# Attention over heads moved from VectorE and GpSimd products to 32x32 TensorE products, with the layout changes on chip

## The chip, the cores and the metric

The kernel runs on the 8 cores of one Trainium2 chip. Each core takes 512 of the 4096 tokens and the whole of the weights; the cores exchange nothing. The metric is the device time of the slowest core in microseconds (us).

## The reference, cut to what matters

```python
x = x + attn(_layernorm(x)); x = x + ffn(_layernorm(x))       # x: 4096 tokens x 256, f32

# attn: per token, 16 heads of 16 numbers attend to each other (no token sees another)
qkv = (x @ W_qkv).reshape(b, s, 3, 16, 16)
scores = einsum('bshd,bsHd->bshH', q, k) / sqrt(16)            # a 16x16 matrix for each token
w = softmax(scores, axis=-1)
attn = einsum('bshH,bsHd->bshd', w, v).reshape(b, s, 256) @ W_out + b_out

# ffn: a router picks 4 of 16 experts; `combine` is 0 for the others
g = silu(x @ W1[e].T) * (x @ W3[e].T) * combine[:, e]          # 16 experts of 176 rows
y = sum over e of g @ W2[e].T;  z = silu(x @ Ws1.T) * (x @ Ws3.T) @ Ws2.T   # shared: 352 rows
return x + y + z
```

## The kernel before

A core has four tiles of 128 tokens, one token to a partition. All experts are computed densely for every token: shared and expert rows are laid end to end (3168 rows) and cut in 7 groups of 512, 512, 512, 512, 512, 384 and 224, so there are 28 ticks `k`, seven to a tile.

Every large product is made as three `fp32r` products: each operand is split into a high part (a rounded copy) and a low part (what the copy leaves), and high by high, high by low and low by high are added in PSUM (`product`, the mm on L1093). The weights come by DMA in 25 loads and are split in 43 pieces of mostly 512 columns: ScalarE writes the high part (L293), and the low part is written by GpSimd (L535), by VectorE (L677, the set `LO_ON_VECTOR`, 12 pieces) or, for the 9 pieces of `LO_ON_TENSOR`, by TensorE (the identity times the piece, minus the identity times the high part, L1209 and L1210) with a copy out by ScalarE (L299). Pieces 0 to 4 are the attention's and the router's weights, each group has five or six more (the last three), and `wait_split` makes TensorE wait for those that it needs.

Per tile the work is: layer norm (`statistics`, `moments`, `variance` and `normalised` on VectorE, the inverse deviation on GpSimd L541), transposes of the tile on TensorE (L1104) and its split (`n1_hi`, `n1_lo`), queries, keys and values (L1093), attention, projection and residual, the second norm, the router (`router`, `router_exp`, then 15 small VectorE steps `routing`), and then the ticks. A tick is: `up` twice (6 products each, for W1 and W3), `silu` on ScalarE, `gated` (the product with h3 and the router's weight; for the ticks of `WEIGHTED_ON_SCALAR` the weights are multiplied in by ScalarE, L353, and VectorE does one product, L880), `g_transposed` (L1181), `g_split` on ScalarE (L371), the low part `g_rest` on VectorE (L891) or, for `GLO_ON_POOL`, a copy by ScalarE (L362) and a subtraction on GpSimd (L595), and `down` (L1198), which adds to one PSUM bank over the seven ticks.

The attention over heads has no TensorE product in tiles 1 to 3. It is an elementwise product of 1024 columns and a sum over 16 neighbours, eight times a tile: four for the scores, four for the outputs. The products are on VectorE (L741) or GpSimd (L574) as `ON_POOL` says, the sums on VectorE (L759). In tile 0 the products are laid out by L252, half of the sums is made by TensorE (L1216, the identity times the product) and the rest by VectorE (L776, L783).

Five engine programs run, each in its own order, written out by hand line by line at the end of its block, and joined by semaphores alone. The order sets where the four attentions lie among the ticks. In TensorE's order `att_transposed(1)` comes after `down(1)`, `att_transposed(2)` after `down(7)` and `att_transposed(3)` after `down(13)`, so the attention of one tile is worked on while TensorE does the ticks of the tile before. PSUM's eight banks are h1 and h3 (two each), gps, y, pa and pb.

Of the kernel before, what the change touches and what calls it, by code (L numbers as in the profile page):

```python
# [19 lines left out]
F32 = mybir.dt.float32  # L20
F32R = mybir.dt.float32r
# [5 lines left out]
P = 128  # L27
# [6 lines left out]
BANK = 512  # L34

# [57 lines left out]
QUAD = 4  # L93
PARTS = HEADS // QUAD
PROD = QUAD * HEADS * HD
ON_POOL = {1: (1, 3, 5, 6, 7), 2: (0, 1, 3, 4, 5, 6), 3: (1, 3, 5, 7)}

GLO_ON_POOL = {4, 5, 6, 7, 8, 9, 10, 11, 13, 14, 15, 17, 18, 21, 22, 23}

WEIGHTED_ON_SCALAR = {0, 1, 2, 3, 4, 6, 8, 9, 10, 11, 12, 14, 16, 21, 25, 27}  # L100

FIRST_REDUCED = 4


def on_pool(t, n):
    return n in ON_POOL.get(t, ())


def products(t, n, pool):

    done = [(u, m) for u in range(1, t + 1) for m in range(2 * PARTS) if (u, m) <= (t, n)]
    return sum(on_pool(u, m) == pool for u, m in done)


def reductions(t, n):

    return FIRST_REDUCED // 2 * (1 + n // PARTS) if t == 0 else FIRST_REDUCED + 2 * PARTS * (t - 1) + n + 1


def buffer_before(t, n):  # L120

    pool = on_pool(t, n)
    for u in range(1, t + 1):
        for m in range(2 * PARTS):
            if on_pool(u, m) == pool and products(u, m, pool) == products(t, n, pool) - 2:
                return reductions(u, m)
    return 0


def build(nc, x, weights, b_out, out):  # L130
    with ExitStack() as ctx:
# [3 lines left out]
        def ps(name):  # L135
            return ctx.enter_context(nc.psum_tensor(name, [P, BANK], F32))

        def sem(name):
            return ctx.enter_context(nc.semaphore(name))


# [5 lines left out]
        neg_ident = sb("neg_ident", [P, P], F32R)  # L147

# [3 lines left out]
        xn = [sb(f"xn{i}", [P, D]) for i in range(2)]  # L152
        nt = [sb(f"nt{i}", [P, 2, KD * P], F32R) for i in range(2)]
        xt = [sb(f"xt{i}", [P, 2, KD * P], F32R) for i in range(2)]
        qk = [sb(f"qk{t}", [P, 2 * D]) for t in range(TILES)]
        vt = [sb(f"vt{t}", [P, D]) for t in range(TILES)]
        prod = [sb(f"prod{i}", [P, PROD]) for i in range(2)]
        pool_prod = [sb(f"pool_prod{i}", [P, PROD]) for i in range(2)]
        score, att = sb("score", [P, D]), sb("att", [P, D])
        top, den, rden = sb("top", [P, HEADS]), sb("den", [P, HEADS]), sb("rden", [P, HEADS])  # L160
        stats, mv = sb("stats", [P, 2 * TILES, 6]), sb("mv", [P, 2 * TILES, 2])
        var, rstd = sb("var", [P, 2 * TILES]), sb("rstd", [P, 2 * TILES])
        neg_half = sb("neg_half", [P, 1])
# [3 lines left out]
        comb = [sb(f"comb{i}", [P, E]) for i in range(2)]  # L167
        hold = sb("hold", [P, 1])

        act_g = sb("act_g", [P, 4 * BANK])  # L170
        act_h = [act_g[:, i * BANK:(i + 1) * BANK] for i in range(2)]
        g = [act_g[:, (2 + i) * BANK:(3 + i) * BANK] for i in range(2)]

        wide_prod = act_g[:, :2 * PROD]
        gt = sb("gt", [P, BANK])
# [3 lines left out]
        assert 2 * BANK <= AT_WO  # L179

        h1, h3 = [ps(f"h1_{i}") for i in range(2)], [ps(f"h3_{i}") for i in range(2)]
        gps, y, pa, pb = ps("gps"), ps("y"), ps("pa"), ps("pb")

        consts, bias_in = sem("consts"), sem("bias_in")
        load_in = [sem(f"load_in{i}") for i in range(LOADS)]
        piece_hi, piece_ps = sem("piece_hi"), sem("piece_ps")
        piece_lo_v, piece_lo_p, piece_lo_a = sem("piece_lo_v"), sem("piece_lo_p"), sem("piece_lo_a")
        first_v, first_p, first_sum = sem("first_v"), sem("first_p"), sem("first_sum")
# [6 lines left out]
        prod_v, prod_p, red_done = sem("prod_v"), sem("prod_p"), sem("red_done")  # L195
        top_done, shifted, exp_done = sem("top_done"), sem("shifted"), sem("exp_done")
        den_done, rden_done, att_done = sem("den_done"), sem("rden_done"), sem("att_done")
# [5 lines left out]
        weighted_done, g_done = sem("weighted_done"), sem("g_done")  # L203
        gt_ps, gt_sb, ghi_done = sem("gt_ps"), sem("gt_sb"), sem("ghi_done")
        glo_v, glo_p = sem("glo_v"), sem("glo_p")
# [20 lines left out]
        def wait_split(eng, until):  # L226

            on_vector, on_tensor = (sum(k in of for k in range(until)) for of in (LO_ON_VECTOR, LO_ON_TENSOR))
            at_least(eng, piece_lo_v, on_vector)
            at_least(eng, piece_lo_a, on_tensor)  # L230
            at_least(eng, piece_lo_p, until - on_vector - on_tensor)

        def piece_bank(k):

            return (gps, y)[sum(j in LO_ON_TENSOR for j in range(k)) % 2]

        def first_part(n, eng):

            i = n % PARTS
            terms = slice(i * 4, (i + 1) * 4)  # L240
            if n < PARTS:
                left = qk[0][:, :D].rearrange("p (a s) -> p a s", s=HD)[:, :, None, terms]
                right = qk[0][:, D:].rearrange("p (b s) -> p b s", s=HD)[:, None, :, terms]
            else:
                left = score[:].rearrange("p (a s) -> p a s", s=HEADS)[:, :, None, terms]
                right = vt[0][:].rearrange("p (b s) -> p b s", s=HEADS)[:, None, :, terms]
            if i < 2:
                to = prod[i][:].rearrange("p (s a b) -> p a b s", s=4, a=HEADS)
            else:
                to = wide_prod.rearrange("p (a b s) -> p a b s", a=HEADS, b=HEADS)[:, :, :, (i - 2) * 4:(i - 1) * 4]  # L250
            shape = [P, HEADS, HEADS, 4]
            return eng.tensor_tensor(to, left.broadcast_to(shape), right.broadcast_to(shape), ALU.mult)  # L252

        def wait_products(eng, t, n):

            at_least(eng, first_v, 2 * PARTS - 2)
            at_least(eng, first_p, 2)
            at_least(eng, prod_v, products(t, n, False))
            at_least(eng, prod_p, products(t, n, True))

        def wait_g_lo(eng, ticks):

            on_pool_too = sum(k in GLO_ON_POOL for k in range(ticks))
            at_least(eng, glo_v, ticks - on_pool_too)
            at_least(eng, glo_p, on_pool_too)
# [21 lines left out]
        def _(act):  # L287
# [7 lines left out]
            def lo_out(k):  # L295

                cols = piece_cols(k)
                act.wait_ge(piece_ps, sum(j in LO_ON_TENSOR for j in range(k + 1)))
                copy(w_lo[:, cols], piece_bank(k)[:, :cols.stop - cols.start], ACT.Copy).then_inc(piece_lo_a, 1)  # L299

# [6 lines left out]
            def queries_keys_out(t):  # L307
                act.wait_ge(qk_ps, t + 1)
                copy(qk[t][:], h1[t % 2][:], ACT.Copy).then_inc(qk_sb, 1)

            def values_out(t):
                act.wait_ge(v_ps, t + 1)
                copy(vt[t][:].rearrange("p (d h) -> p h d", h=HEADS),
                     h3[t % 2][:, :D].rearrange("p (h d) -> p h d", h=HEADS), ACT.Copy).then_inc(v_sb, 1)

            def softmax_exp(t):
                act.wait_ge(shifted, t + 1)
                copy(score[:], score[:], ACT.Exp, scale=float(HD) ** -0.5).then_inc(exp_done, 1)

            def att_hi(t):  # L320
                act.wait_ge(at_ps, t + 1)

                act.wait_ge(v_ps, TILES)
                copy(nt[t % 2][:, 0], pa[:, :D], ACT.Copy).then_inc(at_hi, 1)

            def n2_hi(t):
                act.wait_ge(n_ps[1], t + 1)

                at_least(act, h3_ps, (t - 1) * GROUPS)
                copy(xt[t % 2][:, 0], pa[:, :D], ACT.Copy).then_inc(n_hi[1], 1)  # L330

            def router_exp(t):
                act.wait_ge(gate_ps, t + 1)

                at_least(act, comb_done, t)
                copy(sig[:], pb[:, D:D + E], ACT.Exp, scale=-1.0).then_inc(gate_exp, 1)

            def silu(k):
                n = GROUP_ROWS[k % GROUPS]
                act.wait_ge(h1_ps, k + 1)  # L340

                at_least(act, g_done, k - 1)
                copy(act_h[k % 2][:, :n], h1[k % 2][:, :n], ACT.Silu).then_inc(silu_done, 1)  # L343

            def weighted(k):

                t, grp = divmod(k, GROUPS)
                act.wait_ge(silu_done, k + 1)
                act.wait_ge(comb_done, t + 1)
                for e, c0, c1 in spans(grp):  # L350
                    if e is not None:
                        cols = act_h[k % 2][:, c0:c1]
                        last = copy(cols, cols, ACT.Copy, scale=comb[t % 2][:, e:e + 1])  # L353
                last.then_inc(weighted_done, 1)

            def g_copied(k):

                n, r = CHUNKS[k % GROUPS] * P, CHUNK[k % GROUPS]
# [1059 lines left out]
```

## Time and profile before

| | |
|---|---|
| median of 3 runs | 206.8 us (206.6 to 206.82) |
| span of the profiled execution, slowest core (core 5) | 210.5 us |
| the eight spans | 199.2 to 210.5 us |
| core 2, the longest of the die with the higher clock | 203.8 us |
| TensorE, VectorE, GpSimd, ScalarE busy on core 2 | 161.6, 155.0, 109.7, 98.5 us |

The profiled execution gives a span for each core (first to last instruction) and no time of its own; the cores of one die had a lower granted TensorE clock in it. Core 2 is read below, and its span stands 3.0 us under the median of the runs. TensorE's busy time counts the latency of each matmul as well; where matmuls follow each other, the start of one to the start of the next tells what each costs.

### The profile page before, as it was taken

To read this page: it belongs to the slowest core of one execution; us is meant where nothing else is said; L and a number is where in the kernel's file an instruction comes from. 1 tells how busy PE (TensorE), PEld (TensorE's weight loads), DVE (VectorE), ACT (ScalarE), POOL (GpSimd) and SP (SyncE) were. 2 spreads that over 40 slices of the span, in tenths; PEclk is the share of its full clock that TensorE was granted. 3 is DMA by queue.
4 is the path that set the end of the run, shared out by engine and by line. 5 is a ranking of instruction groups with operands and counts; after the bars stand their busy time and mean duration, and the time that the engine had idled before them with its cause. 6 is when DMAs were issued, how large, how long until landed. Compare 5 with 4: busy or idle time off the path is not lost. (4 is left out here: it accounts for less than half of the span.)

```text
span 210.5 us, 2824 instructions; the slowest of 8 cores (199.2 to 210.5 us)
## 1 busy us (share of the span) xinstructions
PE 175.3 (83%) x915; PEld 149.5 (71%) x915; DVE 155.8 (74%) x276; ACT 98.8 (47%) x211; POOL 110.2 (52%) x79
## 2 busy tenths in 40 slices
PE   0384968488916999799789997997999999999995
PEld 0253657333805889798678897885899998889994
DVE  2299999999999899997987979999835335322341
ACT  4259168058725775545255374343352365125430
POOL 3469969966891488964952655394033210012200
PEclk9999999979985988888868888888888888888888
DMA  6999999700000000000000000000000000000000
GB/s 107 228 336 309 288 309 324 277 9 3 0 0 0 0 3 0 0 5 0 2 0 24 1 5 0 0 0 3 0 0 25 5 0 0 0 0 28 0 0 25
DMA packets 4781, 12.18 MB, mean 58 GB/s; under 512 B 640, under 2 KB 1920, under 8 KB 4768
## 3 DMA queue, kind: packets, MB, share of 16 engines
q1 hardware_dynamic: 4720, 11.88, 18.5%
q0 software_dynamic: 48, 0.13, 0.4%
q8 instruction: 7, 0.11, 0.2%
q14 instruction: 6, 0.05, 0.1%
HBM read 11.49 MB, written 0.52 MB: 57 GB/s over the span
## 5 line engine op out<-in xcount | busy, mean ns | idle before, releaser
L1093 PE MATMUL h<-w_hi,xt 128*128 128x512 f32 (+2 forms) x224 | 71.3, 419 | 9.3 <-DVE w_lo L677 5.9
L1093 PEld LDWEIGHTS h<-w_hi,xt 128*128 128x128 f32 x224 | 44.8, 221 | 15.4 <-DVE w_lo L677 6.3
L595 POOL TENSOR_TENSOR w_lo<-gt,w_hi 128x512 fp32r<-128x512 f32 (+2 forms) x16 | 20.0, 1252 | 48.0 <-ACT w_hi L371 48.0
L535 POOL TENSOR_TENSOR w_lo<-loaded,w_hi 128x512 fp32r<-128x512 f32 x22 | 36.0, 1660 | 7.6 <-ACT w_hi L293 7.6
L1093 PE MATMUL h<-w_lo,xt 128*128 128x512 f32 (+2 forms) x112 | 36.0, 407 | 0.0
L1198 PE MATMUL y<-w_hi 128*128 128x256 f32 (+1 forms) x100 | 31.9, 319 | 0.0
L1198 PE MATMUL y<-w_lo,w_hi 128*128 128x256 f32 (+1 forms) x100 | 30.6, 306 | 0.0
L1198 PE MATMUL y<-w_hi,w_lo 128*128 128x256 f32 (+1 forms) x100 | 30.5, 305 | 0.0
L293 ACT ACTIVATE w_hi<-loaded 128x512 fp32r<-128x512 f32 (+3 forms) x43 | 24.6, 616 | 8.8 <-DMA loaded<-weights 8.6
L1093 PEld LDWEIGHTS h<-w_lo,xt 128*128 128x128 f32 x112 | 23.7, 219 | 3.7
L371 ACT ACTIVATE w_hi<-gps 128x512 fp32r<-128x512 f32 (+2 forms) x28 | 15.4, 549 | 17.2 <-PE gps L1181 11.0
L883 DVE SCALAR_TENSOR_TENSOR act_g<-act_g,comb,h 128x176 f32<-128x176 f32 (+10 forms) x38 | 10.8, 340 | 16.4 <-PE gps L1181 12.2
L1198 PEld LDWEIGHTS y<-w_hi 128*128 128x128 f32 (+1 forms) x100 | 22.2, 222 | 0.5
L1198 PEld LDWEIGHTS y<-w_lo,w_hi 128*128 128x128 f32 (+1 forms) x100 | 22.2, 222 | 0.4
L343 ACT ACTIVATE act_g<-h 128x512 f32<-128x512 f32 (+2 forms) x28 | 15.0, 549 | 15.8 <-PE h L1093 11.1
L1198 PEld LDWEIGHTS y<-w_hi,w_lo 128*128 128x128 f32 (+1 forms) x100 | 22.2, 222 | 0.0
L353 ACT ACTIVATE act_g<-act_g,comb 128x176 f32<-128x176 f32 (+10 forms) x50 | 16.1, 398 | 10.6 <-DVE comb L867 10.5
L574 POOL TENSOR_TENSOR pool_prod<-score,vt 128x1024 f32<-128x1024 f32 x8 | 18.9, 2371 | 2.7 <-DVE att L759 1.4
L362 ACT ACTIVATE gt<-gps 128x512 f32<-128x512 f32 (+2 forms) x16 | 9.0, 563 | 23.2 <-PE gps L1181 21.7
L1181 PE MATMUL gps<-ident,act_g 128*128 128x128 f32 (+1 forms) x100 | 18.2, 308 | 0.3 <-DVE w_lo L891 0.3
L677 DVE TENSOR_TENSOR w_lo<-loaded,w_hi 128x512 fp32r<-128x512 f32 (+2 forms) x12 | 14.6, 1217 | 4.1 <-ACT w_hi L293 4.1
L574 POOL TENSOR_TENSOR pool_prod<-qk 128x1024 f32<-128x1024 f32 x7 | 17.1, 2448 | 0.0
(106 smaller groups left out, 288.6 us busy)
## 6 DMA issues: line engine op xcount, KB each, us to landing
loaded<-weights SPq DMA_DIRECT2D x18, 512.0 KB, 16.7
loaded<-weights SPq DMA_DIRECT2D x4, 256.0 KB, 6.7
out<-xs SPq DMA_DIRECT2D x4, 128.0 KB, 1.7
xs<-x SPq DMA_DIRECT2D x1, 384.0 KB, 8.5
loaded<-weights SPq DMA_DIRECT2D x1, 192.0 KB, 17.2
xs<-x SPq DMA_DIRECT2D x1, 128.0 KB, 2.7
bias<-b_out POOLq DMA_DIRECT2D x1, 128.0 KB, 6.7
loaded<-weights SPq DMA_DIRECT2D x1, 128.0 KB, 20.2
```

What stands on the lines that cost most here:

```text
L293: copy(w_hi[:, piece_cols(k)], unsplit(k), ACT.Copy).then_inc(piece_hi, 1)
L343: copy(act_h[k % 2][:, :n], h1[k % 2][:, :n], ACT.Silu).then_inc(silu_done, 1)
L353: last = copy(cols, cols, ACT.Copy, scale=comb[t % 2][:, e:e + 1])
L371: copy(g_hi[k % 2][:r, :n], gps[:r, :n], ACT.Copy).then_inc(ghi_done, 1)
L535: tt(w_lo[:, piece_cols(k)], unsplit(k), w_hi[:, piece_cols(k)].bitcast(F32), ALU.subtract).then_inc(piece_lo_p, 1)
L574: tt(pool_prod[index % 2].rearrange("p (g h d) -> p g h d", g=QUAD, h=HEADS), left.rearrange("p (h d) -> p h d", h=QUAD)[:, :, None, :].br ...
L595: tt(g_lo[k % 2][:r, :n], gt[:r, :n], g_hi[k % 2][:r, :n].bitcast(F32), ALU.subtract).then_inc(glo_p, 1)
L677: vec.tensor_tensor(w_lo[:, piece_cols(k)], unsplit(k), w_hi[:, piece_cols(k)].bitcast(F32), ALU.subtract).then_inc(piece_lo_v, 1)
L883: last = vec.scalar_tensor_tensor(g[k % 2][:, c0:c1], act_h[k % 2][:, c0:c1], comb[t % 2][:, e:e + 1], h3[k % 2][:, c0:c1], ALU.mult, ALU. ...
L1093: last = mm(to, left(lp, k), right(rp, k), start=(n == 0 and k == 0), stop=(n == 2 and k == KD - 1))
L1181: last = nc.tensor.transpose(gps[:r, j * P:(j + 1) * P], g[k % 2][:, j * r:(j + 1) * r], ident[:])
L1198: last = mm(y[:, :D], gp[k % 2][:r, rows], wp[:r, w], start=(grp == 0 and j == 0 and m == 0), stop=(grp == GROUPS - 1 and j == c - 1 and m ...
```

## The change

Six things change; the three-part products, the groups, the pieces, the norms and the routing's steps stay.

1. **Attention.** Queries, keys and values are written to SBUF with each head padded from 16 to 32 columns. VectorE transposes blocks of 32x32 (two for queries and keys, one for values), after which a head dimension lies on partitions and a column block holds the 16 heads of a token. TensorE multiplies pairs of tokens in f32: `dots` 64 products of 32x32 for the scores, `v_grouped` 64 to bring the values of a pair into one layout, `attended` 64 for the outputs: 192 a tile, 768 in all. The four products of a pair's group lie on the four 32-partition quarters of the array. Two padding rows make the score of two different tokens -1e30 (`FAR`). A padding column of ones gives the softmax's sum. VectorE takes the maximum of 512 columns, subtracts it, transposes blocks, and, behind `attended`, transposes once more, takes the reciprocal and divides.
2. **The old products** (L741, L759, L574, L252, L776, L783, L1216) are gone, with the tables that place them.
3. **The weights' low parts**: 38 pieces on GpSimd, 5 on VectorE, none on TensorE.
4. **The ticks**: the router's weight is always multiplied in by VectorE, and the low part of g is always made by VectorE. GpSimd and ScalarE's L353 and L362 have no part in the ticks.
5. **Order**: all of the attention but `attended(3)` and what follows the attention of tiles 1 to 3 is ahead of the first tick or early among the ticks; each routing is one run of 15 steps.
6. **Buffers**: xt and comb have one buffer for each tile; at is apart from nt.

```diff
-LO_ON_VECTOR = {1, 2, 5, 15, 18, 31, 32, 33, 34, 37, 39, 42}
-LO_ON_TENSOR = {3, 4, 10, 12, 20, 22, 23, 27, 28}
-WEIGHTED_ON_SCALAR = {0, 1, 2, 3, 4, 6, 8, 9, 10, 11, 12, 14, 16, 21, 25, 27}
+GROUP = 2
+PAD = GROUP * HEADS
+PAIRS = PAD // GROUP
+LO_ON_VECTOR = {1, 3, 9, 23, 33}
...
+            def qk_transposed(t):
+                for s in range(2):
+                    vec.transpose(qkvt[:, s].rearrange("p t h -> p h t"), qkv[:, s]).then_inc(qkt_done, 1)
...
+            def shift(t):
+                vec.tensor_tensor(by_pair(score), by_pair(dot[t % 2][:]), top[:, :, None].broadcast_to([P, PAIRS, PAD]),
+                                  ALU.subtract).then_inc(shifted, 1)
+            def score_transposed(t):
+                vec.transpose(scoret[:], score[:]).then_inc(scoret_done, 1)
+            def divided(t):
+                vec.transpose(ao[:], ops[:].rearrange("p (t h) -> p h t", h=HEADS)).then_inc(ao_done, 1)
...
+            def dots(t):
+                pe.wait_ge(qkt_done, 2 * t + 2)
+                at_least(pe, shifted, t - 1)
+                for g in range(PAIRS):
+                    for j in range(4):
+                        quarter, two, to = slice(PAD * j, PAD * j + PAD), slice(2 * g, 2 * g + 2), slice(PAD * g, PAD * g + PAD)
+                        last = mm(dot[t % 2][quarter, to], qkvt[quarter, 0, two, :], qkvt[quarter, 1, two, :], start=True, stop=True)
+                last.then_inc(score_ps, 1)
+            def attended(t):
+                        last = mm(ops[quarter, to], vg[t % 2][quarter, g, :], scoret[quarter, to], start=True, stop=True)
...
```

**TensorE, its first products.** Before (`pb<-prod` is the sum of tile 0's products, `gps<-loaded` a piece's low part):

```order
L1104 MATMUL pa<-ident,xn 128x128 x2
L1093 MATMUL h_0<-w_hi,nt 128x512 x2
L1093 MATMUL h_0<-w_lo,nt 128x512 x2
L1093 MATMUL h_0<-w_hi,nt 128x512 x2
L1209 MATMUL gps<-loaded,ident 128x512
L1210 MATMUL gps<-w_hi,neg_ident 128x512
L1104 MATMUL pa<-ident,xn 128x128 x2
L1093 MATMUL h_0<-w_hi,nt 128x256 x2
L1093 MATMUL h_0<-w_lo,nt 128x256 x2
L1093 MATMUL h_0<-w_hi,nt 128x256 x2
L1216 MATMUL pb<-prod,ident 128x256 x8
```

Now, of the same place (`dot` is the score bank, `vgps` the grouped values, `ops` the outputs):

```order
L805 MATMUL vps<-w_hi,nt 128x256 x2
L849 MATMUL dot<-work 32x32 x64
L860 MATMUL vgps<-ident,work 32x32 x64
L816 MATMUL pa<-ident,xn 128x128 x2
L805 MATMUL qps<-w_hi,nt 128x512 x2
L805 MATMUL qps<-w_lo,nt 128x512 x2
L805 MATMUL qps<-w_hi,nt 128x512 x2
L816 MATMUL pa<-ident,xn 128x128 x2
L871 MATMUL ops<-work,vg 32x32 x64
```

Eleven of the twelve runs of 64 stand ahead of the first `up`, and the twelfth, `attended(3)`, behind `up(2, 1)`.

**VectorE, the attention of the first tile.** Before:

```order
L252 TENSOR_TENSOR prod<-qk 128x256x4 x2
L252 TENSOR_TENSOR act_g<-qk 128x256x4
L715 TENSOR_TENSOR nt<-pa,nt 128x256
L776 TENSOR_REDUCE score<-act_g 128x256
L783 TENSOR_TENSOR score<-pb,score 128x256
```

Now:

```order
L527 STREAM_TRANSPOSE work<-work 128x16x32
L486 BN_STATS stats<-xs 128x6 [waits x_in] x2
L491 BN_AGGR mv<-stats 128x2 [waits n1_stats] x2
L497 TENSOR_SCALAR var<-mv 128x1 [waits n1_mv] x2
L535 STREAM_TRANSPOSE work<-work 128x16x32 [waits consts,v_sb]
L543 TENSOR_REDUCE top<-dot 128x16 [waits score_ps]
```

The wide products and sums are replaced by five block transposes, a maximum and a subtraction for each tile.

**GpSimd, the weights' low parts.** Before:

```order
L535 TENSOR_TENSOR w_lo<-loaded,w_hi 128x512 x3
L574 TENSOR_TENSOR pool_prod<-qk 128x1024 x2
L535 TENSOR_TENSOR w_lo<-loaded,w_hi 128x512
L541 TENSOR_TENSOR rstd<-var,neg_half 128x1
L535 TENSOR_TENSOR w_lo<-loaded,w_hi 128x512 x5
```

Now:

```order
L414 TENSOR_TENSOR w_lo<-loaded,w_hi 128x512 [waits piece_hi] x12
L420 TENSOR_TENSOR rstd<-var,neg_half 128x1 [waits n2_var]
L414 TENSOR_TENSOR w_lo<-loaded,w_hi 128x512 [waits piece_hi] x9
L420 TENSOR_TENSOR rstd<-var,neg_half 128x1 [waits n2_var]
L414 TENSOR_TENSOR w_lo<-loaded,w_hi 128x512 [waits piece_hi] x5
```

The second norm's inverse deviations of tiles 0 and 1 now stand behind pieces 22 and 32 of the weights.

## Rows read from the trace of the kernel before

**Rows 1.** Spans and mean granted TensorE clock of the cores.

```profile
core 2: 203.8 us, clock 0.966
...
core 5: 210.5 us, clock 0.849
```

**Rows 2.** Windows of core 2: busy us (instructions) of PE, PEld, DVE, ACT, POOL; granted clock.

```profile
12.00:62.00 50.00, 35.67 (x149) 24.20 (x147) 48.31 (x61) 28.69 (x58) 41.86 (x25) 1.00 0.58 196
64.70:146.20 81.50, 67.90 (x392) 59.14 (x392) 73.84 (x124) 42.51 (x99) 50.81 (x34) 0.92 0.01 3
146.20:201.20 55.00, 55.00 (x369) 50.34 (x369) 26.00 (x79) 23.58 (x49) 10.30 (x10) 1.00 0.02 6
```

**Rows 3.** Chain of waits of core 2 (start, us, what): one tick's parts, and the end.

```profile
149.64 2.77 PE h L1093 x12
...
158.77 0.71 PE pb L1093 x6
...
168.93 0.57 PE pb L1093 x6
...
188.58 2.12 PE h L1093 x12
190.70 0.44 PE gps L1181 x4
191.14 1.42 PE y L1198 x12
192.56 0.67 PE h L1093 x6
...
201.23 0.42 DVE xs L896
```

**Rows 4.** Groups by line of core 2: count, busy us, mean ns, idle before.

```profile
L741 DVE TENSOR_TENSOR prod<-qk 128x1024 f32<-128x1024 f32 x5 | 9.7, 1934 | 0.0
L759 DVE TENSOR_REDUCE att<-pool_prod 128x64 f32<-128x1024 f32 x8 | 9.7, 1209 | 0.0
L574 POOL TENSOR_TENSOR pool_prod<-qk 128x1024 f32<-128x1024 f32 x7 | 16.6, 2384 | 0.0
L811 DVE TENSOR_TENSOR att<-att,rden 128x256 f32<-128x256 f32 x2 | 3.5, 1725 | 0.0
L371 ACT ACTIVATE w_hi<-gps 128x512 fp32r<-128x512 f32 (+2 forms) x28 | 15.4, 550 | 14.6 <-PE gps L1181 9.6 <-PE y L1198 5.0
```

**Rows 5.** Timeline of core 2, TensorE alone: the first product, and a 32-column matmul.

```profile
9.65 1.19 PE L1093 MATMUL h<-w_hi,nt 128*128 128x512 f32 x2 [2.25 <-DVE nt L715]
10.64 1.05 PE L1093 MATMUL h<-w_lo,nt 128*128 128x512 f32 x2
...
26.80 0.31 PE L1209 MATMUL y<-loaded,ident 128*128 128x32 f32 x2
26.94 0.26 PE L1210 MATMUL y<-w_hi,neg_ident 128*128 128x32 f32 x1
27.05 1.10 PE L1209 MATMUL gps<-loaded,ident 128*128 128x512 f32 x2
...
32.60 1.78 PE L1216 MATMUL pb<-prod,ident 128*128 128x256 f32 x7 [0.30 <-DVE prod L252]
```

**Rows 6.** One VectorE or GpSimd operation at a time: groups by form, and L535 alone.

```profile
L891 DVE TENSOR_TENSOR w_lo<-gps,w_hi 128x512 fp32r<-128x512 f32 x7 | 4.8, 686 | 4.7 <-ACT w_hi L371 4.7
L883 DVE SCALAR_TENSOR_TENSOR act_g<-act_g,comb,h 128x176 f32<-128x176 f32 x17 | 6.2, 391 | 0.0
L867 DVE TENSOR_TENSOR comb<-wsel,wden 128x16 f32<-128x16 f32 x4 | 4.4, 1109 | 0.1
...
L535 POOL TENSOR_TENSOR w_lo<-loaded,w_hi x22: 1250/1294/2913, 5.2 to 87.2; 128x512 fp32r<-128x512 f32 x22
```

**Rows 7.** Chain of waits of core 5 (granted clock 0.81): the same tick's parts.

```profile
149.26 3.15 PE h L1093 x12
...
177.26 1.60 PE y L1198 x12
```

More of the change, by code:

```diff
@@ L226, in wait_split @@
         def wait_split(eng, until):
-            on_vector, on_tensor = (sum(k in of for k in range(until)) for of in (LO_ON_VECTOR, LO_ON_TENSOR))
+            on_vector = sum(k in LO_ON_VECTOR for k in range(until))
             at_least(eng, piece_lo_v, on_vector)
[L230 to L265, printed above, removed]
+            at_least(eng, piece_lo_p, until - on_vector)
         block = ctx.enter_context(nc.Block())
@@ L340, in silu @@
                 act.wait_ge(h1_ps, k + 1)
+                if k < 2:
+                    act.wait_ge(qkt_done, 2 * TILES)
+                    act.wait_ge(vtt_done, TILES)
                 at_least(act, g_done, k - 1)
                 copy(act_h[k % 2][:, :n], h1[k % 2][:, :n], ACT.Silu).then_inc(silu_done, 1)
[L345 to L358, printed above, removed]
-                before = sum(j in GLO_ON_POOL for j in range(k))
-                act.wait_ge(gt_ps, k + 1)
-                at_least(act, glo_p, before)
-                copy(gt[:r, :n], gps[:r, :n], ACT.Copy).then_inc(gt_sb, 1)
             def g_split(k):
@@ L954, in _ @@
-            routing(0, 1, 2)
-            shift(1)
-            routing(0, 3, 4, 5, 6, 7, 8)
-            split_piece(15)
-            routing(0, 9, 10, 11, 12)
-            split_piece(18)
-            routing(0, 13, 14)
-            split_piece(31)
+            routing(0, *range(15))
+            att_lo(1)
             gated(0)
-            product(1, 4)
-            denominator(1)
+            divided(2)
             gated(1)
-            reduced(1, 4)
-            g_rest(0)
-            reduced(1, 5)
@@ L988, in _ @@
             variance(1, 1)
-            g_rest(3)
-            normalised(1, 1)
-            product(2, 2)
-            n2_lo(1)
-            gated(5)
-            reduced(2, 1)
-            reduced(2, 2)
-            gated(6)
-            routing(1, 0)
-            reduced(2, 3)
-            maximum(2)
-            routing(1, 1, 2)
-            split_piece(42)
-            routing(1, 3, 4, 5, 6, 7, 8, 9, 10, 11, 12, 13, 14)
+            g_rest(0)
+            split_piece(33)
+            normalised(1, 1)
+            gated(2)
+            n2_lo(1)
+            divided(3)
+            att_lo(2)
+            gated(3)
+            g_rest(1)
+            gated(4)
+            g_rest(2)
+            gated(5)
+            g_rest(3)
+            routing(1, *range(15))
+            gated(6)
+            g_rest(4)
             gated(7)
-            reduced(2, 4)
+            g_rest(5)
             gated(8)
-            denominator(2)
-            product(2, 7)
+            g_rest(6)
             gated(9)
-            reduced(2, 5)
-            finish(0)
-            product(3, 0)
-            reduced(2, 6)
-            reduced(2, 7)
-            inverse_denominator(2)
-            gated(10)
-            divide(2)
-            reduced(3, 0)
-            att_lo(2)
-            product(3, 2)
+            g_rest(7)
             residual(2)
@@ L1313, in _ @@
-            up(14, 1)
+            up(14, 0)
+            router(2)
+            up(14, 1)
+            g_transposed(11)
+            up(15, 0)
+            down(9)
+            up(15, 1)
+            g_transposed(12)
+            up(16, 0)
             down(10)
-            g_transposed(12)
-            up(15, 0)
-            up(15, 1)
+            up(16, 1)
             down(11)
+            up(17, 0)
             g_transposed(13)
-            up(16, 0)
-            up(16, 1)
-            up(17, 0)
+            down(12)
```

838 lines of the change are left out of this document (323 added, 515 removed).

## The prediction

> **What bounds the kernel now.** I read the cores first [rows 1]. Core 5 sets the span, but at a clock of 0.849 that not all cores have; the median of the runs, 206.8 us, fits core 2 (203.8 us, clock 0.966) and 3.0 us around it. I work on core 2 and add 3.0.
>
> The windows [rows 2] show two kinds of time. From 146.2 to 201.2 us TensorE is busy without a gap and VectorE less than half: TensorE is the bound. From 12 to 62 us VectorE is busy 97% and TensorE 71% by a count that holds latencies; from 64.7 to 146.2 us VectorE still has 91%. There VectorE is the bound, with the wide products and sums of the attention: 9 products of 1.93 us on average and 24 sums of 1.21 us for tiles 1 to 3, and on GpSimd 15 products of 2.4 us [rows 4]. So the change takes away what bounds two thirds of the kernel, and pays on TensorE, which bounds the rest. The whole question is what TensorE's new work costs.
>
> **TensorE's old work that stays.** From the stretch without a gap [rows 3]: a tick of 512 rows has two `up` for 2.77 us, transposes for 0.44 and a `down` for 1.42; the 384 group's two `up` cost 2.12, the 224 group's 2 x 0.67. A tile: 5 x 2.77 + 2.12 + 1.34 = 17.3, `down` 75 matmuls x 0.118 = 8.9, 25 transposes x 0.11 = 2.75; together 28.9 us, four tiles 115.8. Queries and keys are 6 matmuls of 512 columns like half of an up pair, 1.39 x 4 = 5.5; values and projection 0.71 each, x 8 = 5.6 (as the pb group of 0.71); routers 0.57 x 4 = 2.3; 12 pairs of transposes x 0.22 = 2.6. Sum **131.8 us**.
>
> **Removed from TensorE.** The nine pieces (27 matmul records) and the 32 records of L1216, of which seven span 1.78 us, or 0.233 us from start to start [rows 5]: 7.5 us, and some 11 us for the pieces. Both lie where TensorE waits for VectorE anyway, so I count no gain for them by themselves.
>
> **Added to TensorE: 12 runs of 64 products of 32x32.** No row has such a product. An f32 matmul leaves two records: the eight L1216 products of tile 0's first half gave sixteen. So a run is 128 records, each with its weight load. The nearest row is the 32-column product [rows 5]: starts at 26.80 and 26.94 for two records and one more, then 27.05, which is 0.11 us each, and a transpose of 128 columns costs the same 0.11. A wider moving side, 256 columns of a record, costs 0.233, so the 0.11 us is the floor set by loading 128 columns of weights. That gives the ends. Above: 0.11 us for each record, a run 14.1 us, twelve 169 us. Below: the array takes 32 of 128 columns on both sides, and the four quarters work side by side, 0.11/16 us: a run 0.9 us, twelve 10.6. Between them, with a weight load of 32 columns at a quarter of 0.11 us and the products hidden behind the loads of the other quarters, a record costs 0.0275 us. I take that, as it scales only by what the row shows to be the limit: a run is **3.5 us**, twelve **42 us**.
>
> The Trainium skill's page "TensorE: Matmul & The Clock Gate", section "Wait — 56ns, not 53.3ns?", has starts never below about 25 ns however small the product, but about 62 ns for a matmul where the sequencer's microcode decodes it. By the first, twelve runs would be 38 us and the kernel 195; by the second, 95 us and 252. No row of this profile has starts closer than 0.11 us, so none can say which; the second is the rule that speaks against this change.
>
> **Around it on TensorE.** The first product starts at 9.65 us, as now. It runs at half speed there: two matmuls take 0.99 us from start to start [rows 5], against 0.46 later; that costs 1.9 us for the first queries, keys and values. After the end, finish and store take 203.8 - 201.2 = 2.6 us.
>
> **VectorE.** A block transpose of 512 columns isn't in the trace; an operation on 512 columns with a source in PSUM is 0.69 [rows 6], and I take it; the ends are the 0.39 of 176 columns and the 1.21 of a sum over 1024 [rows 4, 6]. Per tile five transposes, a maximum, a subtraction, 7 x 0.69, and the division, 1.7 (L811): 6.5 us, against 15.5 us in each of tiles 1 to 3 before. Up to the first `up`, VectorE has 16 transposes, 8 passes over scores, two divisions, 4 split pieces and the norms, about 35 us from 9 us on, with 3 us of waits: 47 us. By TensorE's count the first `up` starts at 9.65 + 1.9 + 11.8 + 11 x 3.5 = 62 us, plus its waits. So VectorE is covered; it would decide only if a run cost under 2 us. In the ticks VectorE now weights all (four operations for a tick of 512, up to 0.39 each) and subtracts for 0.69: 2.3 us at most in a tick of 4.6 on TensorE. That costs nothing, and ScalarE is left with two operations of 0.55 [rows 4] in a tick.
>
> **GpSimd's 38 pieces** cost 1.25 us alone, the median 1.29 and the longest 2.91 [rows 6], the long ones beside VectorE's two-source products, which go. With the norms and the bias, about 57 us from 10 us on: done near 67. `up(6, 1)` is reached 20 us after the first `up`, near 85. Covered. What stands behind pieces 22 and 32 are the inverse deviations of tiles 0 and 1, due near 58 and 70, when GpSimd is there at about 42 and 56. Covered too; if the pieces took 1.7 us each, the second would be 2 us late at most.
>
> **Waits left on TensorE: 8 us.** 1 us before the first `dots` (a copy by ScalarE and two transposes); 1 us at the first `up` (copy and low part of xt); 2.5 us at `projection(1)`: it needs `att_lo(1)`, which stands behind the 15 steps of routing(0) on VectorE, which I estimate at five times the longest, `comb` with 1.11 [rows 6], and behind ScalarE's exponential for the router, while TensorE has 6 us of work; 3.5 us for the three later routings, which hold `gated` for a tick.
>
> **Sum:** 9.65 + 131.8 + 1.9 + 42 + 8 + 2.6 = 196 us on core 2; with the 3.0 us, **199 us**, 3.8% faster. A measurement can tell 0.2% from no change, 0.4 us. The point from which the kernel is slower: 7.8 us more in twelve runs, a run of 4.15 us, 32 ns a record.
>
> **Rivals.**
> - *The records are dearer (slower).* If a product doesn't run behind the next load, since both are one instruction in the program, a record costs the load and the product, 0.0275 + 0.0275 = 0.055 us: a run is 7.0 us, twelve 84.5, and the kernel 241.5 us. It decides from 32 ns a record. For it: every row has starts at 0.11 us or more, even with 32 moving columns. Against: in the ticks loads do run behind products (0.118 us for a `down` matmul of 256 columns, hardly over the 0.11 of the load). At the upper end, 0.11 us, the time would be 326. Chance 0.33.
> - *The four quarters work side by side (much faster).* A run of 2 us or less: TensorE would need 178 us, and VectorE comes before it: first `up` at 48 us, then 121.6 + 2 of TensorE, 6 of waits and 2.6, 180 us, and 183 with the rest. For it: the four products of a group write four different quarters. Against: they still come one by one from one queue. Chance 0.18. The Trainium skill's same page, "Part 3: Packing small matmuls — row/col tiling", has tiles starting some 4 ns apart; no row here shows it.
> - *The clock (slower).* Cores 4 and 5 do the same tick at a granted clock of 0.81, with 3.15 for 2.77 and 1.60 for 1.42 [rows 3, 7], 13% more. If the denser TensorE work of all cores put all of them there, 123 us x 0.13 = 16 us are added: 215. Or if the small runs themselves leave the clock at the low level, as at 9.65 us, each record doubles. For it: half a die has it already. Against: core 2 is dense for 55 us at 1.00 [rows 2]. Chance 0.12. The same page's Part 1 tells of 13/16 of the clock once three cores of a die run dense matmuls; by that 215 would be the rule, and cores 0 to 3 here speak against it.
>
> **How the numbers follow.** Forecast (25 to 31 ns a record, 193 to 206 us) 0.34, dearer records 0.33, quarters side by side 0.18, clock 0.12; 0.03 stays for a run of just 4.15 us. Faster: 0.34 + 0.18, less a little for waits that I have not seen: 0.49; same 0.03; slower 0.48. The likeliest case is 199 us, with 193 to 206 as its own range. The range for 8 in 10 reaches down to 181 (VectorE's bound less 2 us) and up to 252, which takes in the second rival with 60 ns a record and leaves out its dearer part. It is wide because one price that no row has decides all.
>
> **What the changed profile would show.** Right: `dot`, `vgps` and `ops` with starts 25 to 31 ns apart, a run from 3.2 to 4 us; the first `up` near 65 us; from there TensorE with no long gap; VectorE under 75% up to the first `up`; GpSimd done by 75 us; L805 at 0.231 us from start to start in the ticks. Wrong: a run of 64 over 4.2 us, or under 3; a first `up` that waits for VectorE or for a low part of a weight; long waits of TensorE at `projection(1)` or at the later routings; a granted clock of 0.81 on all cores.

## Result and profile after

The changed kernel takes 209.99 us (median of four runs, 208.78 to 210.58), the kernel before, timed beside it, 206.7 us (205.86 to 206.82). The ratio is 1.0172, with a 95% interval from 1.0128 to 1.0216: **slower by 1.7%**, where the forecast was 199.0 us and faster. The profiled execution took 208.78 us; its slowest core is core 1, with a span of 207.0 us, and all figures of after are of that core. Every ratio below is to the kernel before, timed beside the kernel in question, and two executions of experiment 1 (194.65 and 201.86 us), in which one die had a lower granted clock than the other, are left out of its times and its ratio.

The page: the span, the busy time of each engine, the granted clock in 40 slices of 5.2 us, and the queue that brings instructions.

```profile
span 207.0 us, 5589 instructions; the slowest of 8 cores (203.6 to 207.0 us)
...
PE 169.0 (82%) x2392; PEld 146.9 (71%) x2392; DVE 102.9 (50%) x302; ACT 78.0 (38%) x141; POOL 56.4 (27%) x61
...
PEclk9999859685965558999999999999999999999999
DMA  6999999920000000000000000000000000000000
...
q8 instruction: 19, 0.31, 0.6%
```

VectorE has lost a third of its work, 102.9 us busy for 155.0, and GpSimd half, as meant. TensorE has 7 us more of it, and in the first 80 us it is neither dense nor fast. The windows, in the order of [rows 2], cut at the first `up` and at the point where the clock rises:

```profile
8.59:70.19 61.60, 38.65 (x1473) 31.93 (x1473) 31.80 (x55) 29.12 (x59) 38.37 (x36) 0.77 0.55 177
70.19:79.43 9.24, 9.24 (x27) 7.50 (x27) 3.57 (x25) 6.77 (x10) 1.27 (x2) 0.52 0.00 0
79.43:204.40 124.97, 120.49 (x893) 107.19 (x891) 62.54 (x212) 39.34 (x69) 12.74 (x12) 1.00 0.01 4
```

The third stretch went as forecast. The first two did not, and TensorE's timeline says why (start, duration, group; in brackets the idle time before it and what ended it; "issue" is idle time in which the engine waited for nothing that the profile shows):

```profile
8.59 1.19 PE L805 MATMUL qps<-w_hi,nt 128*128 128x512 f32 x2 [2.32 <-DVE nt L509]
...
13.49 0.77 PE L805 MATMUL vps<-w_hi,nt 128*128 128x256 f32 x2 [2.00 <-issue]
...
17.43 1.93 PE L849 MATMUL dot<-work 32*32 32x32 f32 x128 [2.32 <-DVE work L527]
19.36 1.27 PE L860 MATMUL vgps<-ident,work 32*32 32x32 f32 x77
24.58 0.95 PE L860 MATMUL vgps<-ident,work 32*32 32x32 f32 x51 [3.94 <-issue]
...
33.09 0.70 PE L849 MATMUL dot<-work 32*32 32x32 f32 x58
38.11 1.18 PE L849 MATMUL dot<-work 32*32 32x32 f32 x70 [4.31 <-issue]
...
52.38 1.29 PE L860 MATMUL vgps<-ident,work 32*32 32x32 f32 x128
...
59.70 1.66 PE L849 MATMUL dot<-work 32*32 32x32 f32 x108 [2.52 <-issue]
...
63.59 1.66 PE L860 MATMUL vgps<-ident,work 32*32 32x32 f32 x107 [1.96 <-issue]
...
66.92 1.72 PE L871 MATMUL ops<-work,vg 32*32 32x32 f32 x111 [1.41 <-issue]
...
70.19 1.22 PE L805 MATMUL dot<-w_hi,xt 128*128 128x512 f32 x2 [0.93 <-DVE xt L517]
71.21 1.05 PE L805 MATMUL dot<-w_lo,xt 128*128 128x512 f32 x2
```

Three things are to be seen. **A run of 64 products is short in itself**: 128 records in 1.1 us at the high clock, 8.6 ns each (the row at 52.38), and 1.7 us at half the pace (1.93 with the last one's latency, at 17.43). **Runs are broken in the middle of a group by idle time for which the profile shows no semaphore**, eight times before the first `up`, for 16.7 us in all (3.94, 4.31, 2.52, 1.96 and 1.41 in the rows, and 1.70, 0.56 and 0.28; the 2.00 at 13.49 stands at the head of a group and is another matter, told below). The other cores have 8 to 10 such breaks, 15.8 to 19.9 us, the five largest of these among them on every core, and all breaks of all cores stand on one grid of records, 126 to 128 apart (the 219th, 345th, 472nd and so on to the 1361st): 108 + 20 records lie between the starts at 59.70 and 63.59, 107 + 20 between 63.59 and 66.92. **The first `up` runs at half speed**: 1.02 and 0.85 us from start to start, as at 9.65 us [rows 5], against half of that later. The profile has no value of the granted clock before 21 us on this core and counts it as 1.00, though the matmuls at 8.59 us run at half speed; the true mean of the first window is below 0.77.

### The profile page after: what moved, and what is told of

Its sections match the earlier page's. It is cut to its first block, busy times and chain, and to the rows that moved or that the text cites. A ratio compares the mean times of both kernels' runs of the same rounds, so it can differ in the third digit from the quotient of the medians.

```text
span 207.0 us, 5589 instructions; the slowest of 8 cores (203.6 to 207.0 us)
## 1 busy us (share of the span) xinstructions
PE 169.0 (82%) x2392; PEld 146.9 (71%) x2392; DVE 102.9 (50%) x302; ACT 78.0 (38%) x141; POOL 56.4 (27%) x61
## 4 chain that ended last, share of the span: by engine, by line
PE 72%; issue 11%; DVE 7%; DMA 5%; ACT 3%; SPq 1%; DVEq 0%; ACTq 0%
PE dot L805 15%; PE ops L941 15%; PE vps L805 10%; PE vgps L805 8%; DMA loaded<-weights 5%; PE qps L923 5%; PE qps L805 4%; PE dot L849 4%; PE vgps L860 3%; PE ops L871 3%; PE pb L805 3%; DVE work L636 2%; PE pa L816 1%; DVE work L527 1%; DVE w_lo L644 1%
## 5 line engine op out<-in xcount | busy, mean ns | idle before, releaser
L414 POOL TENSOR_TENSOR w_lo<-loaded,w_hi 128x512 fp32r<-128x512 f32 (+3 forms) x38 | 46.9, 1264 | 7.8 <-ACT w_hi L231 7.8
L805 PE MATMUL dot<-w_hi,xt 128*128 128x512 f32 (+2 forms) x112 | 35.1, 396 | 0.9 <-DVE xt L517 0.9
L941 PE MATMUL ops<-w_hi 128*128 128x256 f32 (+1 forms) x100 | 28.6, 286 | 0.0
L941 PE MATMUL ops<-w_lo,w_hi 128*128 128x256 f32 (+1 forms) x100 | 28.1, 281 | 0.0
L941 PE MATMUL ops<-w_hi,w_lo 128*128 128x256 f32 (+1 forms) x100 | 28.0, 280 | 0.0
L644 DVE TENSOR_TENSOR w_lo<-qps,w_hi 128x512 fp32r<-128x512 f32 (+2 forms) x28 | 17.6, 630 | 15.9 <-ACT w_hi L294 15.8
L805 PEld LDWEIGHTS dot<-w_hi,xt 128*128 128x128 f32 x112 | 19.6, 199 | 3.3 <-DVE xt L517 1.3
L636 DVE SCALAR_TENSOR_TENSOR work<-work,comb,vps 128x176 f32<-128x176 f32 (+10 forms) x44 | 12.6, 343 | 13.7 <-PE qps L923 8.7
L941 PEld LDWEIGHTS ops<-w_hi 128*128 128x128 f32 (+1 forms) x100 | 18.8, 188 | 0.6
L941 PEld LDWEIGHTS ops<-w_lo,w_hi 128*128 128x128 f32 (+1 forms) x100 | 18.8, 188 | 0.6
L805 PE MATMUL vps<-w_hi,xt 128*128 128x512 f32 (+2 forms) x56 | 17.9, 402 | 1.2 <-DVE work L636 1.2
L941 PEld LDWEIGHTS ops<-w_hi,w_lo 128*128 128x128 f32 (+1 forms) x100 | 18.8, 188 | 0.0
```

The lines of the kernel that those rows point to most:

```text
L414: tt(w_lo[:, piece_cols(k)], unsplit(k), w_hi[:, piece_cols(k)].bitcast(F32), ALU.subtract).then_inc(piece_lo_p, 1)
L636: last = vec.scalar_tensor_tensor(g[k % 2][:, c0:c1], act_h[k % 2][:, c0:c1], comb[t][:, e:e + 1], h3[k % 2][:, c0:c1], ALU.mult, ALU.mult)
L644: vec.tensor_tensor(g_lo[k % 2][:r, :n], gps[:r, :n], g_hi[k % 2][:r, :n].bitcast(F32), ALU.subtract).then_inc(glo_done, 1)
L805: last = mm(to, left(lp, k), right(rp, k), start=(n == 0 and k == 0), stop=(n == 2 and k == KD - 1))
L941: last = mm(y[:, :D], gp[k % 2][:r, rows], wp[:r, w], start=(grp == 0 and j == 0 and m == 0), stop=(grp == GROUPS - 1 and j == c - 1 and m ...
```

## The experiments

**Theory.** TensorE's instructions come to it in blocks of 256, and a product of 32x32 is four of them (two matmuls and two weight loads), so a block is 64 products. Such a block is worked off in 1.1 to 1.7 us, faster than the next one arrives. The Trainium skill, page "Runtime: NRT & Kernel Launch", section "Instruction fetch mechanics", has instructions fetched in blocks of 16 KiB, or 256 instructions, through a DMA queue of the sequencer's own; the trace agrees on the size (19 packets, 0.31 MB), but where runs of small products are worked off it disagrees with the "mostly hidden" of that section by the 16.7 us above. The times of these packets, which the kept trace holds, tie the two together: on core 1 each of the eight breaks ends 2.26 to 2.44 us after the start of a packet of 16384 bytes, and the 74 breaks of the eight cores all end 2.2 to 2.9 us after one. Rivals: the records themselves are dear, or the low clock alone accounts for the loss.

**1. Half of the products, each with 64 columns.** The shapes in PSUM stay; the scores and outputs of every second group are those of other tokens, so attention's values are not the reference's.

```diff
-                for g in range(PAIRS):
+                for g in range(0, PAIRS, 2):
...
-   last = mm(dot[t % 2][quarter, to], qkvt[quarter, 0, two, :], qkvt[quarter, 1, two, :], start=True, stop=True)
+   last = mm(dot[t % 2][quarter, to], qkvt[quarter, 0, two, :], qkvt[quarter, 1, four, :], start=True, stop=True)
```

> Each run issues 32 products with 64 moving columns in place of 64 with 32, so TensorE's instructions of the attention are halved and its columns stay; half of each bank then holds products of the wrong pair, so the attention's values are not the reference's. Theory A: six blocks fewer, stalls named issue under 3 us in all, 188 to 194 us. Theory B: the products' columns are the same, so 207 to 210 us, with stalls as before. Theory C (the low granted clock between 50 and 79 us is a cause of its own): less than 3 us more than theory A and a clock that stays at 0.5 near 60 to 75 us.

Measured: 190.38 and 189.28 us, ratio 0.9226 (0.9151 to 0.9302). Four breaks are left where there were eight (core 3):

```profile
32.38 0.42 PE L860 MATMUL vgps<-ident,work 32*32 32x64 f32 x15 [1.24 <-issue]
...
39.40 0.65 PE L860 MATMUL vgps<-ident,work 32*32 32x64 f32 x32 [2.27 <-issue]
...
43.64 0.81 PE L849 MATMUL dot<-work 32*32 32x64 f32 x43 [0.65 <-issue]
...
47.13 0.87 PE L871 MATMUL ops<-work,vg 32*32 32x64 f32 x47 [1.50 <-issue]
```

They add up to 5.7 us, 11.0 less, though not under the 3 us that were expected. The small products are busy for 14.7 us (4.6 + 5.4 + 4.7 by line), against 22.3 with the last run, 7.6 less. The two make 18.6 us, and the spans, 207.0 and 188.6, differ by 18.4; the first `up` at the high clock (its six matmuls take 1.49 us) and longer waits for VectorE cancel in the rest. The same columns flow in half as many instructions, so what is paid for is instructions, and the first `up` has its full speed back once they are fewer. The packets fall from 19 to 13: 384 products fewer, 64 to a packet.

**2. Each product twice.**

```diff
-                        last = mm(dot[t % 2]...
+                        for _ in range(2):
+                            last = mm(dot[t % 2]...
```

> Each of the 768 products is issued twice in a row with the same result. Theory A: twelve blocks more at 3.3 to 3.9 us, 40 to 47 us on top, 248 to 258 us, with stalls 127 pairs apart through every run. Theory B (what a run costs is its time in the array, 1.1 us at full clock and 1.7 at half): 13 to 20 us on top, 223 to 230 us.

Measured: 258.54 us (one run, just above the 248 to 258 of theory A and far from theory B's 223 to 230), 31 packets: 768 products more, again 64 to a packet. Late in the attention, with no weights on the way, core 0 shows the bare period:

```profile
93.40 1.98 PE L850 MATMUL dot<-work 32*32 32x32 f32 x128 [1.95 <-issue]
97.41 1.68 PE L850 MATMUL dot<-work 32*32 32x32 f32 x106 [2.02 <-issue]
...
101.33 1.98 PE L862 MATMUL vgps<-ident,work 32*32 32x32 f32 x128 [1.95 <-issue]
105.06 1.68 PE L862 MATMUL vgps<-ident,work 32*32 32x32 f32 x106 [1.75 <-issue]
...
108.44 1.79 PE L874 MATMUL ops<-work,vg 32*32 32x32 f32 x116 [1.40 <-issue]
```

A block of 128 records takes 3.4 to 4.0 us from start to start, half of it idle. Early in the same kernel, while the weights arrive, blocks begin at 24.96, 31.70 and 39.00 us, 6.7 and 7.3 us apart, with the DMA engines 97% busy:

```profile
24.96 0.90 PE L850 MATMUL dot<-work 32*32 32x32 f32 x48 [4.81 <-issue]
...
31.70 1.98 PE L862 MATMUL vgps<-ident,work 32*32 32x32 f32 x128 [4.76 <-issue]
39.00 1.01 PE L862 MATMUL vgps<-ident,work 32*32 32x32 f32 x51 [5.31 <-issue]
```

```profile
24.00:39.00 15.00, 3.97 (x257) 3.70 (x257) 2.68 (x6) 0.00 (x0) 1.95 (x2) 1.00 0.97 326
```

The breaks sum to 38.8 us (12.7 before `dot`, 17.7 before `vgps`, 8.4 before `ops`), 22.1 more than in the changed kernel, and the products' own time to 46.7 us, 24.4 more; together 46.5 of the 49.7 us between the spans. The low clock alone can't do this. The block at 31.70 us takes 1.98 us with the last latency, which is the pace of the low level (the 1.00 of the window tells nothing, as this core has no value of the clock before 45 us), and even so 5.3 us of its 7.3 are idle.

**3. The weights kept back.** That the transfer of weights lengthens the fetch was so far a matter of time and place. Here SyncE issues the experts' weights only when the first grouped values are in SBUF.

```diff
-            for k in range(PIECES_QKV, LOADS):
+            for k in range(PIECES_QKV, PIECES_ATT):
+                load(k)
+            sp.wait_ge(vg_sb, 1)
+            for k in range(PIECES_ATT, LOADS):
                 load(k)
...
-            split_piece(5, 6, 7, 8, 9, 10, 11, 12)
             values_grouped(0)
+            split_piece(5, 6, 7, 8, 9, 10, 11, 12)
```

> The changed kernel, but the loads of the weights of the experts are issued only once the first tile's grouped values are in SBUF, so that no transfer of weights runs beside the first two blocks of small products. Theory (the stall of 3.9 us at the end of the first 127 pairs of records, against 1.4 to 2.5 for the later ones, is the instruction fetch slowed by the weights' transfer, which shares the DMA engines): the first stall falls to 2.5 us or less, and the time from the first dots to the end of the first 127 pairs of small products falls by 1.5 us or more. Rival (the first stall is longer for another reason, such as a start that was not prefetched): it stays at 3.5 us or more. The total may be longer by up to 10 us, as the weights come later.

Measured: 217.39 us (one run; the weights are late and TensorE waits 10.3 us for the second tile). On core 2:

```profile
15.55 1.93 PE L852 MATMUL dot<-work 32*32 32x32 f32 x128 [1.39 <-DVE work L530]
20.12 0.64 PE L863 MATMUL vgps<-ident,work 32*32 32x32 f32 x51 [1.38 <-issue]
...
44.23 1.18 PE L852 MATMUL dot<-work 32*32 32x32 f32 x70 [3.75 <-issue]
```

From 15.55 to 20.12 us the DMA engines are 2% busy, against 99% from 17.43 to 24.58 us in the changed kernel. The first break falls from 3.94 to 1.38 us, at the same record, and on all cores from 3.94 to 5.67 us to 0.82 to 1.66. From the first `dots` to its end it is 4.57 us, against 7.15. The second, now beside the delayed transfer, stays long with 3.75. So it is the transfer, and not the start of the stream. The packet itself isn't slower beside the transfer (0.92 us, against 1.22 here): it starts later, 4.71 us behind the first `dots` and not 1.96.

**4. The values grouped by VectorE.** If instructions are what is paid for, the cheapest 256 products to drop are those of `v_grouped`: a block transpose of 512 columns does the same, and the run on TensorE and ScalarE's copy go.

```diff
+            def v_grouped(t):
+                dve.wait_ge(vtt_done, t + 1)
+                at_least(dve, o_ps, t - 1)
+                vec.transpose(vg[t % 2][:].rearrange("p g d -> p (g d)"),
+                              qkvt[:, 2].rearrange("p t h -> p (t h)")).then_inc(vg_sb, 1)
```

> The runs of v_grouped are replaced by one more block transpose on VectorE for each tile; 256 products (512 records with their weight loads) and four copies by ScalarE go. Theory A (TensorE's instructions arrive in blocks of 256, which is 127 or 128 pairs of weight load and matmul, and a block takes 3.3 to 3.9 us to come when it is used up faster): four blocks fewer, 13 to 16 us less, stalls named issue down from 17 us to under 8, and the places of the stalls move to other products but stay 127 pairs apart; with some of the low clock gone too, 192 to 197 us. Theory B (the stalls belong to the products or to the transfer of the weights, not to a count of instructions): only the time in the products goes, 4 x 1.1 to 1.7 us, so 203 to 206 us, and the two stalls of 4 us before 42 us stay where they are in time.

Measured: 194.07 us (193.32 to 194.81), ratio **0.942** (0.9362 to 0.9478): 5.8% faster than the kernel before, with 15 packets. Four breaks with 8.3 us are left on core 2 (4.15, 0.16, 1.46, 2.52), 8.4 less, and the 7.4 us of `vgps` are gone. The first `up` starts at 56.52 instead of 70.19 us, which is 13.7 of the 14.1 us between the spans (192.9):

```profile
53.26 1.71 PE L860 MATMUL ops<-work,vg 32*32 32x32 f32 x109 [2.52 <-issue]
54.89 0.69 PE L816 MATMUL pa<-ident,xm 128*128 128x128 f32 x2
56.52 1.22 PE L805 MATMUL dot<-w_hi,xt 128*128 128x512 f32 x2 [0.93 <-DVE xt L507]
```

**5. Order.** Two kernels tried to move `attended(2)` behind `up(0, 0)` and `router(0)`. The first left ScalarE's exponentials of tile 3 where they stood:

```diff
-            score_transposed(3)
             n2_lo(0)
+            score_transposed(3)
...
-            attended(2)
             n2_transposed(0)
             up(0, 0)
             router(0)
+            attended(2)
```

> The first experiment's kernel, with attended(2) behind the first up and router and VectorE's n2_lo(0) ahead of score_transposed(3), so that the first up waits neither for a run of products nor behind it. Theory A: the block that attended(2) needs is loaded while up and router run: another 2 to 5 us less than the first experiment, 188 to 194 us. Theory B: only the order of the same work changes, under 2 us.

Measured: 200.39 us, ratio 0.9742 (0.9681 to 0.9803), 6 us worse than without the move and outside both expectations. `softmax_exp(3)` now waits 5.91 us on ScalarE, since its scores are transposed only behind `attended(2)`, and `silu(0)` and `router_exp(0)` are queued behind it. ScalarE and TensorE on core 4:

```profile
59.92 0.63 ACT L257 ACTIVATE work<-work 128x512 f32<-128x512 f32 x1 [5.91 <-DVE work L550]
```

```profile
68.57 0.80 PE L805 MATMUL pb<-w_hi,at 128*128 128x256 f32 x2 [4.92 <-DVE at L503]
```

TensorE waits 4.92 us at `projection(1)`, and what follows runs at the low clock again (two matmuls of 512 columns at 70.02 are 0.85 us from start to start).

The second moves `score_transposed(3)` behind `routing(0)` and `att_lo(1)`, and `softmax_exp(3)` behind `router_exp(0)`, `split_piece(42)` and `att_hi(1)`:

```diff
-            score_transposed(3)
             n2_lo(0)
             routing(0, *range(15))
             att_lo(1)
+            score_transposed(3)
...
-            softmax_exp(3)
...
             router_exp(0)
             split_piece(42)
             att_hi(1)
+            softmax_exp(3)
```

> The grouped values are made by VectorE, attended(2) stands behind up(0, 0) and router(0) on TensorE, score_transposed(3) behind routing(0) and att_lo(1) on VectorE, and softmax_exp(3) behind router_exp(0), split_piece(42) and att_hi(1) on ScalarE. Theory (the order of ScalarE and VectorE ahead of projection(1) cost 4.9 us of wait in the kernel before this one): the wait of TensorE at projection(1) falls below 1.5 us, the first up stays near 54 us, and the time is 188 to 193 us, against 194.1 with the values on VectorE alone. Rival (the instruction stream is what counts; a run of 64 stalls wherever it stands): the stall moves with attended(2) and score_transposed(3), and the time is 193 to 196 us.

Measured: 194.43 us, ratio 0.9447 (0.9407 to 0.9486). The wait at `projection(1)` is gone (on core 0 it starts at 65.90 without idle time before it), but the time is that of experiment 4, not the 188 to 193 us expected: the rival's range held, though not by its mechanism, as `attended(2)` shows no break at its new place. The break of 2.52 us ahead of `attended(2)` went too; in its place TensorE waits 2.99 us for VectorE's `xm` (L494) before the second norm's transposes. The fetch had filled a wait that is there anyway.

**6. The clock.** Products whose result nobody reads are put where TensorE waits: eight of 512 columns ahead of `n2_transposed(0)`, three behind it, on top of the second order kernel and on top of experiment 4.

```diff
+            filler(8)
             n2_transposed(0)
+            filler(3)
             up(0, 0)
```

> As the kernel with the new order, and 8 products of 512 columns (their result is not used) ahead of n2_transposed(0) and 3 behind it. Theory (small products leave the clock at the low level; only dense work lifts it, and the dense work that lifts it is done at half speed whatever it is): the first six products of up take 1.4 to 1.5 us and not 2.7 to 2.9, but the fillers cost 2.5 to 4 us ahead of them, so that the time is within 1.5 us of the kernel without them. Rival (the low level belongs to the stretch, through the other cores or through the transfers): the first up stays at 2.7 us or more with the fillers, and the time is 3 to 5 us longer.

> The kernel with the values grouped by VectorE, in its own order, and 8 products of 512 columns (their result is not used) ahead of n2_transposed(0) and 3 behind it. Theory (dense work that lifts the clock is done at half speed whatever it is): the first up takes 1.4 to 1.6 us for six products and not 2.9, the first up starts 1.5 to 3.5 us later than at 56.5 us, and the time is 192.5 to 195.5 us against 194.1. Rival (the low level isn't lifted by dense work there): first up at 2.9 us for six, and 196.5 us or more.

Measured: 193.5 us, ratio 0.9399 (0.9359 to 0.944), and 194.94 us, ratio 0.9482 (0.9438 to 0.9526). Both intervals overlap those of the kernels without the products (194.43 and 194.07 us). The first `up` of the former (core 0):

```profile
49.44 3.18 PE L855 MATMUL qps<-w_hi 128*128 128x512 f32 x8
52.42 0.63 PE L816 MATMUL pa<-ident,xm 128*128 128x128 f32 x2
52.70 1.37 PE L855 MATMUL qps<-w_hi 128*128 128x512 f32 x3
53.98 0.72 PE L805 MATMUL dot<-w_hi,xt 128*128 128x512 f32 x2
54.54 0.63 PE L805 MATMUL dot<-w_lo,xt 128*128 128x512 f32 x2
```

Its six matmuls take 1.49 us instead of 2.72, and the `up` that the kernel without them starts at 63.04 starts at 59.12 us, 3.9 us earlier. But 2.00 us are given back at once in a wait at `projection(1)`, since `routing(0)` and `att_lo(1)` on VectorE don't come earlier, and 1.05 at L816 (72.17 us). When the second tile's first `up` starts, 0.5 us are left (84.97 and 85.49). So the low clock is a cost of its own and dense work lifts it, but here most of it lies over VectorE's chain. In experiment 4's order the eight products stand behind the break and push the first `up` back from 56.52 to 58.52 us, and nothing is gained.

## Why the prediction was wrong, by its steps

Up to the first `up` the sum had 1.9 + 11.8 + 38.5 + 2 = 54.2 us from the first product on; measured are 61.6. From there to the end of TensorE it had 129.5, measured are 134.2. By its terms:

- **The price of a run** ("a record costs 0.0275 us": the mechanism failed, the size was right by luck). By itself a record costs 8.6 ns at the high clock and 13.2 at the low one, and the eleven runs are busy for 20.96 us (8.09 + 7.36 + 5.51) where 38.5 stood. But the stream of instructions adds 16.7 us. Together 37.7 us: the term was nearly right in size, with the wrong mechanism, and 0.0275 us is no more than an accident beside the 26 to 31 ns that a block's 3.3 to 4.0 us make of its 128 records. The reasoning from the load of 128 columns scaled the wrong thing.
- **The four quarters side by side** was right about the record (a run of 2 us or less) and wrong about the time, for the same reason.
- **The clock** is the first step whose size failed: the sum charges it only 1.9 us, for the first queries, keys and values, and leaves the rest to a rival with a chance of 0.12, whose second form came true in part: around the small products the granted clock is 0.77 before the first `up` and 0.52 for 9.24 us behind it, against 1.00 in the same stretch of before [rows 2]. Other products before the first `up` are busy for 17.7 us instead of 13.7 (11.8 + 1.9), 4.0 more, a little of it latencies that busy time counts. The 27 records behind it took 9.24 us, and the same work by [rows 3] 4.96: 4.3 more. Its first form, 0.81 on all cores, did not come.
- **The waits** ahead of the first `up`, the second step whose size failed, were put at 2 us. Idle are 22.95 us, so 6.25 are left beside the breaks: 2.32 for the first block transposes, 0.93 for the second tile's `nt`, 0.93 for the `xt` of the first `up`, 2.0 named "issue" ahead of the first values, and 0.1 in small gaps. That is 4.3 more than forecast. The 2.0 are no break of the stream: the first values (13.49) start 0.10 us after GpSimd ends the low part of a piece of weights (L414, from 12.13 for 1.26 us), and on the other cores that show this gap, 0.24 us at most, they start 0.10 us after such an operation too. So this part belongs to core 1.
- The balance: runs -17.5, breaks +16.7, clock +4.0 and +4.3, waits +4.3, an earlier first product (8.59) -1.1, small terms behind the first `up` +0.4; 196 + 11 = 207 us. The **offset** of 3.0 was 1.8 us in all four runs.
- **VectorE** was covered, and the block transpose of 512 columns, taken at 0.69, took 0.68 to 0.72 in `score_transposed` and `divided`, which write in order, and 1.05 in `qk_transposed` and `v_transposed`, which write with a stride. The **routing** was mis-sized: 3.1 us for the first (75.28 to 78.42) and not 5.5; no wait came at `projection(1)`. **GpSimd** finished at 95.1 and not near 67 us, since it waited 25 us for the variances of later tiles; no engine waited for these late pieces. The **ticks and the tail**, 2.6 us, went as told.
- The Trainium skill, page "TensorE: Matmul & The Clock Gate", section "Wait — 56ns, not 53.3ns?", would have 25 ns between starts: here they are 8.6 ns apart, so the measurement decides against it for these shapes. Its "Part 3: Packing small matmuls — row/col tiling" (4 ns) is nearer.

What failed as a whole: the forecast priced the new products by what the array does, and had no term for how the instructions reach the engine, though the change multiplies TensorE's records by 2.6 (915 to 2392). A run and its breaks came to 3.4 us (37.7 over eleven), under the breakeven of 4.15, so by that term alone the kernel would have been faster. What turned the sign is that the forecast let TensorE run at full speed behind its first products (8.3 us of low clock, of which the sum had nothing) and put the waits at 2 us (4.3 more). The low clock isn't independent of the new products: with half of them the first `up` takes 1.49 us for its six matmuls, and dense products ahead of it do the same. What share of the 8.3 us is due to the breaks and what to the products themselves, no run separates.

## What to carry to other kernels

Where an engine is given many tiny instructions, count instructions as well as work: here a block of 64 small products came every 3.3 to 4.0 us where TensorE waited for it, and every 6.7 to 7.3 beside a full transfer, while its products took 1.1 to 1.7. A layout change that another engine makes with one instruction is worth taking off TensorE even if TensorE needs only 1.1 us for it: that edit turned 1.7% slower into 5.8% faster. Idle time named "issue" in the middle of a group, at the same record on every core, is the sign to look for; "issue" alone is not, as the 2.00 us ahead of the first values show.

## What the runs showed of the hardware

- A product of 32x32 in f32, two records, takes 17 ns at the high clock when products go round the four quarters (8.6 ns a record, 52.38 us), a thirteenth of the 0.11 us that a record with 128 columns of weights takes [rows 5].
- The breaks depend on the transfer of weights: 6.7 to 7.3 us a block with the DMA engines 97% busy, 3.4 to 4.0 without (experiment 2); the first break 3.94 us with it and 1.38 without (experiment 3).
- A break ends 2.2 to 2.9 us after the start of a 16384-byte packet of instructions (74 of 74 in the changed kernel); the transfer of weights makes that packet start later, and not take longer.
- Dense blocks showed no break: from 79.43 us on TensorE is busy for 120.49 of 124.97 us, and `attended(3)`, a run of 64 products with dense work before and behind it, has none either.
- TensorE's clock stands at 0.52 of full speed, its lower level, 1.2 GHz, for 9 us of unbroken work behind runs of small products and breaks, and rises to 2.4 GHz earlier if dense products precede it.
